# Second MoE matmul: the two parts of W2 side by side, one product of 512 columns in place of two of 256

## The chip, the cores and the metric

The kernel runs on one core of a Trainium2 chip. The metric is the device time of one execution in microseconds (us), lower is better. A profiled execution has two numbers: its device time, and the span of its trace, from the first recorded instruction to the last.

## The reference, cut to what matters

A cross attention is added to x, and then a mixture of experts: 4096 tokens of 256 features, 8 experts, 2 experts a token, at most C = round(2 · 4096 · 1.05 / 8) = 1075 tokens an expert. The change lies in the second product of each expert, `h @ W2 + b2`.

```python
x = x + xattn(layernorm(x), ctx_768, Wq, bq, Wk, bk, Wv, bv)
x = x + ffn(layernorm(x), Wg, W1, b1, W2, b2)

def ffn(x, Wg, W1, b1, W2, b2):          # E = 8 experts, D = 256, H = 1024, all float32
    gates = softmax(xf @ Wg.T)
    topw, topi = top_k(gates, 2)
    ...
    # buf[e]: the tokens of expert e, at most C = 1075
    h = gelu(einsum('ecd,edh->ech', buf, W1) + b1[:, None, :], approximate=False)
    y = einsum('ech,ehd->ecd', h, W2) + b2[:, None, :]
    ...
    # out[t]: the sum over the token's 2 experts of weight * y
```

## The kernel before

The first 100 us or so are the attention, the gates and the routing table. The rest, about 410 us, is the mixture of experts. It writes the rows x + attention to the output first, and each expert's result is then added into the output by an indirect DMA (a scatter with addition).

The 1075 slots of an expert make 9 tiles of at most 128 tokens; three tiles are a unit (`UT = 3`), three units an expert (`UE = 3`), 24 units in all, six in each of four passes (`BODY = 6`). The last tile of an expert has 52 rows. A unit's first product makes the hidden values, transposed: 8 chunks `c` of 128 hidden features by 384 tokens (308 in the third unit of an expert). Every factor is split into a high and a low part in the format float32r (`w1_hi`, `w1_lo`, `in_hi`, `in_lo`, `h_hi`, `h_lo`, `w2_hi`, `w2_lo`), and a product is the sum of three: high·high, high·low, low·high.

What each engine does for one unit:

- TensorE (PE): `up` makes chunk c in one of three banks `ps_up` (6 matmuls of 384 or 308 columns); `turn` transposes the gathered rows of a unit two ahead. `down` makes tile j of the second product in `ps_y[j]`, rows = tokens, 256 columns = features, from 8 chunks of 3 matmuls: `h_hi` against `w2_hi`, `h_hi` against `w2_lo`, `h_lo` against `w2_hi`. Here `h` is the stationary factor (loaded as weights), W2 the moving one. The units that come third in an expert, in the first three passes, take `down_across` instead: W2 is stationary there, and the result is turned back by PE (`turn_back`) into other banks. So 18 of 24 units are ordinary, and 6 are "across".
- ScalarE (ACT): `normalise` the gathered rows, `input_high`, `gelu` on each chunk, `w1_high` and `w2_high` for the next expert, and `scale`: `y_out` = `y_sum` times the gate.
- VectorE (DVE): `hidden_high` and `hidden_low` on each chunk, `input_low`, `w1_low` and `w2_low`, and `add_bias`: `y_sum` = bank + b2.
- GpSimd (POOL): per tile a `gather` for the unit four ahead (line 516) and the scatter of `y_out` (line 562). A scatter waits for the scatter before it to have landed (`y_added`), since two of them may add to the same row.

The order of the work is written out by hand (`step3` of each engine). In a step, PE does for c = 0..7: `up(u+1, c)`, then `down(u, c)`, three chunk products (j, c) at a time, so that tile 0 is finished in part 2, tile 1 in part 5, tile 2 in part 7. DVE adds the bias of tile 0 behind chunk 2, of tile 1 behind chunk 5, of tile 2 at the step's end; ACT scales behind that. An across unit's three tiles are all finished at the end of its step. In the last pass, the fourth and fifth unit do all of `down` first and then all of `up`.

The scatters' order and their waits, on POOL:

```python
pool.wait_ge(y_ready, tile + UT + 1)
pool.wait_ge(y_added, 16 * (tile + 2 * UT))
pool.indirect_dma_start(
    out[:, :], bass.IndirectOffsetOnAxis(ap=unit_token[0:n_rows, u, j:j + 1], axis=0),
    y_out[0:n_rows, u % 2, j, :], None, compute_op=ALU.add,
).then_inc(y_added, 16)
```

Of the kernel before, what the change touches and what calls it, by code (L numbers as in the profile page):

```python
# [20 lines left out]
P = 128  # L21
F32 = mybir.dt.float32
F32R = mybir.dt.float32r
# [3 lines left out]
ALU = mybir.AluOpType  # L27
# [14 lines left out]
def xattn_moe(nc, x, ctx, Wq, bq, Wk, bk, Wv, bv, Wg, W1, b1, W2, b2, out):  # L42
    B, S, D = x.shape
# [8 lines left out]
    HC = H // P  # L52
    CR = CD - P
    ST = -(-C // P)
    UT = 3
    UE = ST // UT
# [3 lines left out]
    UNITS = E * UE  # L60
    BODY = 2 * UE
# [18 lines left out]
    with ExitStack() as stack:  # L80
        def sb(name, shape, dt=F32):
            return stack.enter_context(nc.sbuf_tensor(name, shape, dt))

        def sem(name):
            return stack.enter_context(nc.semaphore(name))
# [8 lines left out]
        ps_up, ps_turn, ps_y = bank[0:3], bank[3:5], bank[5:8]  # L94
        ps_back = (ps_y[2], ps_turn[1], ps_turn[0])
# [8 lines left out]
        w1_raw = sb("w1_raw", [P, KD, H])  # L104
        w2_raw = sb("w2_raw", [P, HC, D])
        w1_hi, w1_lo = [sb("w1_hi0", [P, KD, H], F32R)], [sb("w1_lo0", [P, KD, H], F32R)]
        w2_hi, w2_lo = [sb("w2_hi0", [P, HC, D], F32R)], [sb("w2_lo0", [P, HC, D], F32R)]
        b2_wide = sb("b2_wide", [P, 2, D])
        trash_gelu = sb("trash_gelu", [P, 1])
        gathered = sb("gathered", [P, 3, UT, RW])  # L110
# [93 lines left out]
        gate_of = sb("gate_of", [P, 3, UT])  # L204
        w1_hi.append(sb("w1_hi1", [P, KD, H], F32R))
        w1_lo.append(sb("w1_lo1", [P, KD, H], F32R))
        w2_hi.append(sb("w2_hi1", [P, HC, D], F32R))
        w2_lo.append(sb("w2_lo1", [P, HC, D], F32R))
        in_hi = [sb(f"in_hi{i}", [P, KD, UT * P], F32R) for i in range(2)]
        in_lo = [sb(f"in_lo{i}", [P, KD, UT * P], F32R) for i in range(2)]  # L210
        h_f32 = sb("h_f32", [P, 3, UT * P])
# [1 line left out]
        h_lo = [sb(f"h_lo{i}", [P, HC, UT * P], F32R) for i in range(2)]  # L213
        yT = sb("yT", [P, KD, UT * P])
        y_sum = sb("y_sum", [P, UT, D])
        y_out = sb("y_out", [P, 2, UT, D])


# [46 lines left out]
        w1_hi_made, w1_lo_made, w2_hi_made, w2_lo_made = sem("w1_hi_made"), sem("w1_lo_made"), sem("w2_hi_made"), sem("w2_lo_made")  # L265
        rows_in = [sem(f"rows_in{i}") for i in range(3)]
        first_in = [sem(f"first_in{i}") for i in range(UT)]
        gelu_loaded = sem("gelu_loaded")
        unit_token_made, gate_copied = sem("unit_token_made"), sem("gate_copied")
        rows_normed = sem("rows_normed")  # L270
        turned, in_hi_made, in_lo_made = sem("turned"), sem("in_hi_made"), sem("in_lo_made")
# [2 lines left out]
        down_made, y_summed, y_ready, y_added = sem("down_made"), sem("y_summed"), sem("y_ready"), sem("y_added")  # L274
# [39 lines left out]
        def tile_rows(u, j):  # L314
            return LAST if u % UE == UE - 1 and j == UT - 1 else P
# [7 lines left out]
        def behind_across(it, u):  # L323

            return u % UE == 0 and not (it == UNITS // BODY - 1 and u >= UE)

        def is_across(u, last):

            return u % UE == UE - 1 and not last
# [241 lines left out]
        def _(act):  # L571
# [22 lines left out]
                act.copy(w1h[:, b], raw[:, b]).then_inc(w1_hi_made, 1)  # L594

            def w2_high(e, par, b):
                w2h, raw = (a[:].rearrange("p (b c) d -> p b (c d)", b=4) for a in (w2_hi[par], w2_raw))
                act.copy(w2h[:, b], raw[:, b]).then_inc(w2_hi_made, 1)

            def copy_counts(chunk):  # L600

# [9 lines left out]
            def step1(s):  # L611
# [47 lines left out]
                if s >= STEPS - 8:  # L659
                    i = s - (STEPS - 8)  # L660
                    if i == 0:
                        act.wait_ge(w1_in, 16)
                    if i == 4:
                        act.wait_ge(w2_in, 16)
                    (w1_high, w2_high)[i // 4](0, 0, i % 4)
# [55 lines left out]
            def step3(it, u, last):  # L721
# [27 lines left out]
                for c in range(HC):  # L749
                    if not last or u + 1 < BODY:  # L750
                        gelu(it, u + 1, c)
                    if 0 < c <= UT and (not last or u + 2 < BODY):
                        normalise(it, u + 2, c - 1)
                    if c % 2 == 1 and (not last or u < UE):

                        if u % UE == 0:
                            act.wait_ge(w1_in, 16 * (e + 2))
                            act.wait_ge(up_made, HC * unit + 1)
                            w1_high(e + 1, par, c // 2)
                        if u % UE == 1:  # L760
                            act.wait_ge(w2_in, 16 * (e + 2))
                            act.wait_ge(down_made, upto(UT * (unit - 1) + 1))
                            w2_high(e + 1, par, c // 2)
                    if c == 2:
                        scale(it, u, 0)
                    if c == 5 and (not last or u + 2 < BODY):
                        input_high(it, u + 2)
                    if c == 5:
                        scale(it, u, 1)
# [6 lines left out]
        def _(dve):  # L776
# [77 lines left out]
            n = 0  # L854
# [204 lines left out]
                dve.tensor_tensor(w1l[:, b], raw[:, b], w1h[:, b].bitcast(F32), ALU.subtract).then_inc(w1_lo_made, 1)  # L1059

            def w2_low(e, par, b):
                w2h, w2l, raw = (a[:].rearrange("p (b c) d -> p b (c d)", b=4) for a in (w2_hi[par], w2_lo[par], w2_raw))
                dve.wait_ge(w2_hi_made, 4 * e + b + 1)
                dve.tensor_tensor(w2l[:, b], raw[:, b], w2h[:, b].bitcast(F32), ALU.subtract).then_inc(w2_lo_made, 1)

            dve.wait_ge(hot_free, TOP_K * CHUNKS)
            then(dve.tensor_copy(table[:], ps_table[:, NT:2 * NT]))
# [5 lines left out]
            for b in range(4):  # L1073
                w2_low(0, 0, b)
# [23 lines left out]
            def add_bias(it, u, j, across=False):  # L1098
                unit, par, m = BODY * it + u, (u // UE) % 2, tile_rows(u, j)
                tile = UT * unit + j  # L1100
                if u % UE == 0 and j == 0:
                    dve.wait_ge(b2_in[par], 16 * (it + 1))
                dve.wait_ge(down_made, tile + 2)
                dve.wait_ge(y_ready, tile + 1)
                dve.tensor_tensor(y_sum[0:m, j], (ps_back if across else ps_y)[j][0:m, 0:D], b2_wide[0:m, par], ALU.add).then_inc(y_summed, 1)  # L1105

            input_low(0, 0)
            for c in range(HC):
# [7 lines left out]
            def step3(it, u, last):  # L1116
# [5 lines left out]
                if last and BODY - 4 < u < BODY - 1:  # L1122

                    for j in range(UT):
                        add_bias(it, u, j)
                late = is_across(u, last) or (last and BODY - 4 < u < BODY - 1)
                for c in range(HC):
                    if more:
                        hidden_high(it, u + 1, c)
                        if c:  # L1130
                            hidden_low(it, u + 1, c - 1)
                    if c % 2 == 1 and (not last or u < UE):
                        if u % UE == 0:
                            w1_low(e + 1, par, c // 2)
                        if u % UE == 1:
                            w2_low(e + 1, par, c // 2)
                    if c == 2 and not late:
                        add_bias(it, u, 0)
                    if c == 5 and not late:
                        add_bias(it, u, 1)  # L1140
                    if c == 6 and (not last or u + 2 < BODY):
                        input_low(it, u + 2)
# [12 lines left out]
        def _(pe):  # L1155
# [207 lines left out]
            def down(it, u, part):  # L1363
                unit, e, par = BODY * it + u, 2 * it + u // UE, (u // UE) % 2
                if u % UE == 0 and part == 0:
                    pe.wait_ge(w2_hi_made, 4 * e + 4)
                    pe.wait_ge(w2_lo_made, 4 * e + 4)
                for q in range(UT * part, UT * (part + 1)):
                    j, c = q // HC, q % HC
                    m = tile_rows(u, j)  # L1370
                    to = ps_y[j][0:m, 0:D]
                    if c == 0 and not behind_across(it, u):
                        pe.wait_ge(y_summed, UT * unit + j + 1)
                    elif c == 0 and j == UT - 1:
                        pe.wait_ge(y_summed, UT * unit + 1)
                    if j == 0:
                        pe.wait_ge(h_lo_made, HC * unit + c + 1)
                    hi, lo = (h[u % 2][:, c, j * P:j * P + m] for h in (h_hi, h_lo))
                    pe.matmul(to, hi, w2_hi[par][:, c, :], start=(c == 0), stop=False)  # L1379
                    pe.matmul(to, hi, w2_lo[par][:, c, :], start=False, stop=False)  # L1380
                    ins = pe.matmul(to, lo, w2_hi[par][:, c, :], start=False, stop=(c == HC - 1))  # L1381
                    if c == HC - 1:
                        ins.then_inc(down_made, 1)
# [97 lines left out]
```

## Time and profile before

| | us |
|---|---|
| time, median of 3 runs | 527.46 (526.78 to 529.58) |
| profiled execution, device time | 527.03 |
| its span | 525.3 |
| PE busy | 490.9 (93%) |
| PE weight loads (PEld) busy | 469.4 (89%) |
| VectorE busy | 311.7 (59%) |
| ScalarE busy | 288.3 (55%) |
| GpSimd busy | 259.2 (49%) |

Matmuls are pipelined: a matmul's own duration in the trace overlaps that of the next, so the distance from one start to the next is what it costs PE. The duration of a scatter row on POOL is the work of issuing it, not the time until the data have landed. A share of busy time is an average over stages; which engine sets the end has to be read from the waits.

### The profile page before, as it was taken

To read this page: it belongs to the slowest core of one execution; us is meant where nothing else is said; L and a number is where in the kernel's file an instruction comes from. 1 tells how busy PE (TensorE), PEld (TensorE's weight loads), DVE (VectorE), ACT (ScalarE), POOL (GpSimd) and SP (SyncE) were. 2 spreads that over 40 slices of the span, in tenths; PEclk is the share of its full clock that TensorE was granted. 3 is DMA by queue.
4 is the path that set the end of the run, shared out by engine and by line. 5 is a ranking of instruction groups with operands and counts; after the bars stand their busy time and mean duration, and the time that the engine had idled before them with its cause. 6 is when DMAs were issued, how large, how long until landed. Compare 5 with 4: busy or idle time off the path is not lost. (4 is left out here: it accounts for less than half of the span.)

```text
span 525.3 us, 9863 instructions
## 1 busy us (share of the span) xinstructions
PE 490.9 (93%) x3422; PEld 469.4 (89%) x3424; DVE 311.7 (59%) x845; ACT 288.3 (55%) x721; POOL 259.2 (49%) x310
## 2 busy tenths in 40 slices
PE   6987976999999999999999999999999999999990
PEld 4876854799999999999999999999999999999990
DVE  7568888476556664666466545665575556553440
ACT  3699993364645464645565555654655455534330
POOL 8456663644542645354454544464554465533332
PEclk9999975899999999999999999999999999999996
DMA  5867542261551255234434343444345233321221
GB/s 165 297 207 188 185 137 75 77 229 23 130 127 32 40 137 119 51 71 105 120 56 121 66 113 60 122 89 87 54 121 128 36 65 54 57 32 15 31 32 14
DMA packets 46322, 50.80 MB, mean 97 GB/s; under 512 B 10676, under 2 KB 42028, under 8 KB 46272
## 3 DMA queue, kind: packets, MB, share of 16 engines
q0 software_dynamic: 15040, 18.33, 21.4%
q1 hardware_dynamic: 29872, 31.32, 18.9%
q10 hardware_dynamic: 1360, 0.53, 0.4%
q8 instruction: 27, 0.44, 0.4%
q14 instruction: 23, 0.19, 0.1%
HBM read 32.41 MB, written 17.73 MB: 95 GB/s over the span
## 5 line engine op out<-in xcount | busy, mean ns | idle before, releaser
L562 POOL DMA_INDIRECT out_dram<-y_out,unit_token x72 | 120.9, 1679 | 189.0 <-issue 118.6
L696 ACT ACTIVATE h_f<-bank,b1T 128x384 f32<-128x384 f32 (+1 forms) x192 | 104.6, 554 | 100.2 <-PE bank L1360 99.4
L1091 DVE CAST h_hi<-h_f 128x384 fp32r<-128x384 f32 (+1 forms) x192 | 70.0, 365 | 149.4 <-ACT h_f L696 147.2
L1356 PE MATMUL bank<-in_hi,w_hi 128*128 128x384 f32 (+1 forms) x384 | 126.2, 329 | 0.1
L1360 PE MATMUL bank<-in_lo,w_hi 128*128 128x384 f32 (+1 forms) x384 | 125.3, 326 | 0.0
L1357 PE MATMUL bank<-in_hi,w_lo 128*128 128x384 f32 (+1 forms) x384 | 125.1, 326 | 0.0
L1379 PE MATMUL bank<-w_hi,h_hi 128*128 128x256 f32 (+1 forms) x432 | 123.1, 285 | 0.1
L1380 PE MATMUL bank<-w_lo,h_hi 128*128 128x256 f32 (+1 forms) x432 | 121.6, 282 | 0.0
L1381 PE MATMUL bank<-w_hi,h_lo 128*128 128x256 f32 (+1 forms) x432 | 121.6, 282 | 0.0
L1096 DVE TENSOR_TENSOR h_lo<-h_f,h_hi 128x384 fp32r<-128x384 f32 (+1 forms) x192 | 99.6, 523 | 0.0
L719 ACT ACTIVATE y_out<-y_sum,gate_of 128x256 f32<-128x256 f32 (+1 forms) x72 | 35.4, 508 | 85.4 <-issue 57.2
L516 POOL DMA_INDIRECT gathered<-rows_scratch,unit_token x63 | 65.9, 1046 | 30.8 <-issue 14.2
L1379 PEld LDWEIGHTS bank<-w_hi,h_hi 128*128 128x128 f32 (+1 forms) x432 | 80.4, 186 | 0.8 <-DVE h_lo L1096 0.3
L1380 PEld LDWEIGHTS bank<-w_lo,h_hi 128*128 128x128 f32 (+1 forms) x432 | 80.6, 187 | 0.1
L1381 PEld LDWEIGHTS bank<-w_hi,h_lo 128*128 128x128 f32 (+1 forms) x432 | 80.6, 187 | 0.0
L1356 PEld LDWEIGHTS bank<-in_hi,w_hi 128*128 128x128 f32 x384 | 72.4, 189 | 0.4 <-issue 0.4
L1357 PEld LDWEIGHTS bank<-in_hi,w_lo 128*128 128x128 f32 x384 | 72.5, 189 | 0.0
L1360 PEld LDWEIGHTS bank<-in_lo,w_hi 128*128 128x128 f32 x384 | 72.1, 188 | 0.3 <-DVE in_lo L1082 0.2
L680 ACT ACTIVATE gathered<-gathered 128x256 f32<-128x256 f32 (+1 forms) x69 | 40.9, 592 | 0.0
L1105 DVE TENSOR_TENSOR y_sum<-bank,b_wide 128x256 f32<-128x256 f32 (+1 forms) x72 | 28.9, 414 | 18.0 <-PE bank L1381 18.0
L1396 PE MATMUL bank<-h_hi,w_hi 128*128 128x308 f32 x96 | 29.8, 310 | 0.0
L1397 PE MATMUL bank<-h_hi,w_lo 128*128 128x308 f32 x96 | 29.3, 306 | 0.0
(175 smaller groups left out, 679.9 us busy)
## 6 DMA issues: line engine op xcount, KB each, us to landing
w_raw<-in_L_ffn_W_dram SPq DMA_DIRECT2D x16, 1024.0 KB, 6.0
out_dram<-x SPq DMA_DIRECT2D x16, 256.0 KB
rows_scratch<-x SPq DMA_DIRECT2D x16, 256.0 KB
x_sb<-in_x_dram SPq DMA_DIRECT2D x15, 256.0 KB, 3.1
out_dram<-y_out,unit_token POOLq DMA_INDIRECT x72, 3.9
b_wide<-in_L_ffn_b_dram SPq DMA_DIRECT2D x8, 128.0 KB, 3.0
gathered<-rows_scratch,unit_token POOLq DMA_INDIRECT x63, 2.9
wq_sb<-in_L_xattn_Wq_dram ACTq DMA_DIRECT2D x1, 256.0 KB, 3.5
```

What stands on the lines that cost most here:

```text
L516: pool.indirect_dma_start(gathered[0:n_rows, ring, j, :], None, rows_dram[:, :], bass.IndirectOffsetOnAxis(ap=unit_token[0:n_rows, index, ...
L562: pool.indirect_dma_start(out[:, :], bass.IndirectOffsetOnAxis(ap=unit_token[0:n_rows, u, j:j + 1], axis=0), y_out[0:n_rows, u % 2, j, :], ...
L680: act.activation(gathered[0:m, ring, j, 0:D], gathered[0:m, ring, j, 0:D], ACT.Identity, scale=gathered[0:m, ring, j, XW:XW + 1], bias=gat ...
L696: act.activation(h_f32[:, chunk % 3, 0:N], ps_up[chunk % 3][:, 0:N], ACT.Gelu, bias=cols(b1T, HC * e + c, 1)).then_inc(gelu_made, 1)
L1091: dve.tensor_copy(h_hi[u % 2][:, c, 0:N], h_f32[:, chunk % 3, 0:N]).then_inc(h_hi_made, 1)
L1096: dve.tensor_tensor(h_lo[u % 2][:, c, 0:N], h_f32[:, chunk % 3, 0:N], h_hi[u % 2][:, c, 0:N].bitcast(F32), ALU.subtract).then_inc(h_lo_mad ...
L1356: pe.matmul(to, w1_hi[par][:, k, cut], hi, start=(k == 0), stop=False)
L1357: pe.matmul(to, w1_lo[par][:, k, cut], hi, start=False, stop=False)
L1360: ins = pe.matmul(to, w1_hi[par][:, k, cut], lo, start=False, stop=(k == KD - 1))
L1379: pe.matmul(to, hi, w2_hi[par][:, c, :], start=(c == 0), stop=False)
L1380: pe.matmul(to, hi, w2_lo[par][:, c, :], start=False, stop=False)
L1381: ins = pe.matmul(to, lo, w2_hi[par][:, c, :], start=False, stop=(c == HC - 1))
```

## The change

The two parts of W2 are kept in one tile `w2_both` of [128, 8 chunks, 2, 256], high and low next to each other, in place of two tiles. In `down`, one matmul of 512 columns (a whole bank) replaces the two of 256 that had the same stationary `h_hi`: the left half of the bank collects `h_hi·w2_hi`, the right half `h_hi·w2_lo`. The matmul of `h_lo` against `w2_hi` adds to the left half as before. `add_bias` of an ordinary unit then takes two operations on VectorE: right half + b2 into a new tile `y_part`, then left half + `y_part` into `y_sum`, with a wait of VectorE for its own first operation (`y_parted`). The across units compute as before, out of slices of `w2_both`.

```diff
-        w2_hi, w2_lo = [sb("w2_hi0", [P, HC, D], F32R)], [sb("w2_lo0", [P, HC, D], F32R)]
+        w2_both = [sb("w2_both0", [P, HC, 2, D], F32R)]
...
+        w2_both.append(sb("w2_both1", [P, HC, 2, D], F32R))
+        w2_hi, w2_lo = [w[:, :, 0] for w in w2_both], [w[:, :, 1] for w in w2_both]
...
+        y_part = sb("y_part", [P, D])
...
+        def turned_units(it, u):
+
+            return min((BODY * it + u) // UE, 2 * (UNITS // BODY - 1))
...
             def w2_high(e, par, b):
-                w2h, raw = (a[:].rearrange("p (b c) d -> p b (c d)", b=4) for a in (w2_hi[par], w2_raw))
-                act.copy(w2h[:, b], raw[:, b]).then_inc(w2_hi_made, 1)
+                two = slice(2 * b, 2 * b + 2)
+                act.copy(w2_hi[par][:, two], w2_raw[:, two]).then_inc(w2_hi_made, 1)
...
-                dve.tensor_tensor(y_sum[0:m, j], (ps_back if across else ps_y)[j][0:m, 0:D], b2_wide[0:m, par], ALU.add).then_inc(y_summed, 1)
+                if across:
+                    dve.tensor_tensor(y_sum[0:m, j], ps_back[j][0:m, 0:D], b2_wide[0:m, par], ALU.add).then_inc(y_summed, 1)
+                else:
+                    dve.wait_ge(y_summed, UT + tile)
+                    dve.tensor_tensor(y_part[0:m], ps_y[j][0:m, D:2 * D], b2_wide[0:m, par], ALU.add).then_inc(y_parted, 1)
+                    dve.wait_ge(y_parted, tile - UT * turned_units(it, u) + 1)
+                    dve.tensor_tensor(y_sum[0:m, j], ps_y[j][0:m, 0:D], y_part[0:m], ALU.add).then_inc(y_summed, 1)
...
-                    pe.matmul(to, hi, w2_hi[par][:, c, :], start=(c == 0), stop=False)
-                    pe.matmul(to, hi, w2_lo[par][:, c, :], start=False, stop=False)
+                    pe.matmul(ps_y[j][0:m, :], hi, w2_both[par][:, c].rearrange("p n d -> p (n d)"), start=(c == 0), stop=False)
                     ins = pe.matmul(to, lo, w2_hi[par][:, c, :], start=False, stop=(c == HC - 1))
```

On PE, one part of `down` (three chunk products, behind a chunk of `up`) stands in the program of before like this:

```order
L1379 MATMUL bank<-w_hi,h_hi 128x256
L1380 MATMUL bank<-w_lo,h_hi 128x256
L1381 MATMUL bank<-w_hi,h_lo 128x256
L1379 MATMUL bank<-w_hi,h_hi 128x256
L1380 MATMUL bank<-w_lo,h_hi 128x256
L1381 MATMUL bank<-w_hi,h_lo 128x256
```

and in the changed one like this:

```order
L1391 MATMUL bank<-w_both,h_hi 128x512
L1392 MATMUL bank<-w_both,h_lo 128x256
L1391 MATMUL bank<-w_both,h_hi 128x512
L1392 MATMUL bank<-w_both,h_lo 128x256
L1391 MATMUL bank<-w_both,h_hi 128x512
```

Nothing else moves on PE: 432 matmuls of 256 columns and 432 weight loads go, and 432 matmuls have 512 columns in place of 256.

On VectorE, around the add of tile 0 of an ordinary unit, between the chunks of the next unit (`h_hi`, `h_lo`) and the low part of the next expert's W2 (`w_lo`, line 1064), stands before:

```order
L1091 CAST h_hi<-h_f 128x308 [waits gelu_made]
L1096 TENSOR_TENSOR h_lo<-h_f,h_hi 128x308 [waits h_hi_made]
L1105 TENSOR_TENSOR y_sum<-bank,b_wide 128x256 [waits y_ready,down_made]
L1091 CAST h_hi<-h_f 128x308 [waits gelu_made]
L1096 TENSOR_TENSOR h_lo<-h_f,h_hi 128x308 [waits h_hi_made]
L1064 TENSOR_TENSOR w_lo<-w_raw,w_hi 128x512 [waits w2_hi_made]
```

and in the changed kernel:

```order
L1097 CAST h_hi<-h_f 128x308 [waits gelu_made]
L1102 TENSOR_TENSOR h_lo<-h_f,h_hi 128x308 [waits h_hi_made]
L1115 TENSOR_TENSOR y_part<-bank,b_wide 128x256 [waits y_summed,y_ready,down_made]
L1117 TENSOR_TENSOR y_sum<-bank,y_part 128x256 [waits y_parted]
L1097 CAST h_hi<-h_f 128x308 [waits gelu_made]
L1102 TENSOR_TENSOR h_lo<-h_f,h_hi 128x308 [waits h_hi_made]
L1070 TENSOR_TENSOR w_both<-w_raw,w_both 128x2x256 [waits w2_hi_made]
```

One add has become two, at the same place; the second waits for the first. This holds for 54 tiles (18 ordinary units of three); the 18 tiles of the across units keep one add.

## Rows read from the trace of the kernel before

**Rows 1.** Busy us (instructions) by engine in the first and last of six stretches.

```profile
core 0: us, PE busy (x) PEld busy (x) DVE busy (x) ACT busy (x) POOL busy (x), PEclk, DMA share, GB/s
140.00:200.00 60.00, 60.00 (x429) 59.24 (x428) 35.56 (x88) 32.70 (x69) 28.66 (x23) 1.00 0.38 78
...
440.00:500.00 60.00, 59.90 (x443) 59.03 (x442) 29.58 (x75) 27.43 (x56) 25.49 (x18) 1.00 0.27 34
```

**Rows 2.** The chain that ended last: start us, us, what.

```profile
513.42 1.55 DMA out_dram<-y_out,unit_token
514.98 2.82 issue
517.79 2.03 POOLq L80
```

**Rows 3.** Scatters on POOL, in order of time: start, us, idle before, releaser.

```profile
262.36 1.61 POOL L562 DMA_INDIRECT out_dram<-y_out,unit_token  x1 [1.82 <-issue]
...
267.55 1.61 POOL L562 DMA_INDIRECT out_dram<-y_out,unit_token  x1 [1.40 <-ACT y_out L719]
...
369.35 1.60 POOL L562 DMA_INDIRECT out_dram<-y_out,unit_token  x1 [2.94 <-ACT y_out L719]
...
415.16 1.60 POOL L562 DMA_INDIRECT out_dram<-y_out,unit_token  x1 [3.07 <-issue]
...
420.28 1.60 POOL L562 DMA_INDIRECT out_dram<-y_out,unit_token  x1 [0.31 <-ACT y_out L719]
...
518.05 1.78 POOL L562 DMA_INDIRECT out_dram<-y_out,unit_token  x1 [3.07 <-issue]
```

**Rows 4.** The same scatters from 420 us to the end, together.

```profile
L562 POOL DMA_INDIRECT out_dram<-y_out,unit_token x21: 1552/1596/2007, 420.3 to 518.0; - x21
...
DMA to landing us min/median/max: 3.7/3.9/5.2
```

**Rows 5.** `scale` on ACT: across units end (x3), and the very last tile.

```profile
367.98 1.31 ACT L719 ACTIVATE y_out<-y_sum,gate_of 128x256 f32<-128x256 f32 x3 [1.92 <-DVE y_sum L1105]
418.64 1.31 ACT L719 ACTIVATE y_out<-y_sum,gate_of 128x256 f32<-128x256 f32 x3 [1.77 <-DMA out_dram<-y_out,unit_token]
...
511.89 0.51 ACT L719 ACTIVATE y_out<-y_sum,gate_of 52x256 f32<-52x256 f32 x1 [2.29 <-DMA out_dram<-y_out,unit_token]
```

**Rows 6.** Matmuls on PE at ends of unmixed runs: start, us, line, columns.

```profile
477.26 0.34 PE L1356 MATMUL bank<-in_hi,w_hi 128*128 128x384 f32 x1
482.29 0.34 PE L1360 MATMUL bank<-in_lo,w_hi 128*128 128x384 f32 x1
495.88 0.31 PE L1356 MATMUL bank<-in_hi,w_hi 128*128 128x308 f32 x1
502.61 0.28 PE L1379 MATMUL bank<-w_hi,h_hi 128*128 128x256 f32 x1
511.05 0.28 PE L1381 MATMUL bank<-w_hi,h_lo 128*52 128x256 f32 x1
```

**Rows 7.** Groups of the page: count, busy us, mean ns, idle before.

```profile
L1379 PE MATMUL bank<-w_hi,h_hi 128*128 128x256 f32 (+1 forms) x432 | 123.1, 285 | 0.1
...
L1380 PEld LDWEIGHTS bank<-w_lo,h_hi 128*128 128x128 f32 (+1 forms) x432 | 80.6, 187 | 0.1
L1096 DVE TENSOR_TENSOR h_lo<-h_f,h_hi 128x384 fp32r<-128x384 f32 (+1 forms) x192 | 99.6, 523 | 0.0
...
L1105 DVE TENSOR_TENSOR y_sum<-bank,b_wide 128x256 f32<-128x256 f32 (+1 forms) x72 | 28.9, 414 | 18.0 <-PE bank L1381 18.0
```

**Rows 8.** VectorE: three adds of an across unit, back to back.

```profile
316.44 1.07 DVE L1105 TENSOR_TENSOR y_sum<-bank,b_wide 128x256 f32<-128x256 f32 x3
```

**Rows 9.** Two gelus on ACT, queued behind the scale of a third tile.

```profile
285.18 0.91 ACT L696 ACTIVATE h_f<-bank,b1T 128x308 f32<-128x308 f32 x2
```

**Rows 10.** Chunks of `up` on PE around it, three banks in turn.

```profile
282.34 0.31 PE L1356 MATMUL bank<-in_hi,w_hi 128*128 128x308 f32 x1
...
288.10 0.31 PE L1356 MATMUL bank<-in_hi,w_hi 128*128 128x308 f32 x1
```

More of the change, by code:

```diff
@@ L206, in xattn_moe @@
         w1_lo.append(sb("w1_lo1", [P, KD, H], F32R))
-        w2_hi.append(sb("w2_hi1", [P, HC, D], F32R))
-        w2_lo.append(sb("w2_lo1", [P, HC, D], F32R))
+        w2_both.append(sb("w2_both1", [P, HC, 2, D], F32R))
+        w2_hi, w2_lo = [w[:, :, 0] for w in w2_both], [w[:, :, 1] for w in w2_both]
         in_hi = [sb(f"in_hi{i}", [P, KD, UT * P], F32R) for i in range(2)]
@@ L268, in xattn_moe @@
         gelu_loaded = sem("gelu_loaded")
+        y_parted = sem("y_parted")
         unit_token_made, gate_copied = sem("unit_token_made"), sem("gate_copied")
@@ L1061, in w2_low @@
             def w2_low(e, par, b):
-                w2h, w2l, raw = (a[:].rearrange("p (b c) d -> p b (c d)", b=4) for a in (w2_hi[par], w2_lo[par], w2_raw))
+                two = slice(2 * b, 2 * b + 2)
                 dve.wait_ge(w2_hi_made, 4 * e + b + 1)
-                dve.tensor_tensor(w2l[:, b], raw[:, b], w2h[:, b].bitcast(F32), ALU.subtract).then_inc(w2_lo_made, 1)
+                dve.tensor_tensor(w2_lo[par][:, two], w2_raw[:, two], w2_hi[par][:, two].bitcast(F32), ALU.subtract).then_inc(w2_lo_made, 1)
             dve.wait_ge(hot_free, TOP_K * CHUNKS)
```

## The prediction

> **What bounds the kernel now.** I read the stretches first. From 140 to 200 us PE is busy 60.00 of 60 us, and from 440 to 500 us still 59.90 [rows 1], so within the mixture of experts PE sets the pace; VectorE and ScalarE have some 40% of the time free. Then the chain that ended last, which says something else: its last pieces are not PE but a scatter into the output, the waiting around it and the closing instructions [rows 2]. So I followed the scatters on POOL [rows 3]. Each waits until the one before has landed, which takes 3.7 to 5.2 us from its issue, median 3.9 [rows 4], and from 420.28 us to 518.05 us there are 21 of them [rows 3, 4]: 97.77 us over 20 intervals is 4.89 us each, about one landing time plus the work to start the next. They run as a closed chain. The last tile is a good witness: its scale ends at 511.89 + 0.51 = 512.40 us [rows 5], its scatter starts at 518.05 us. PE could finish 5.6 us later and the end would stay where it is.
>
> Where does the chain hang on PE, then? Where an across unit ends. Its three tiles come out together, and the first of their scatters starts soon after its scale: at 369.35 us behind 367.98 + 0.51 = 368.49, that is 0.86 us later, and at 420.28 us behind 419.15, 1.13 us later [rows 3, 5]. After 420.28 there is no such point. So the reader is to see two machines: PE, which sets the start of the scatter at 420.28 us, and the chain of scatters, which sets everything from there to the end. **A gain on PE reaches the end only as far as it moves that scatter.** The two machines are also nearly equally fast. One expert takes PE 418.64 − 367.98 = 50.66 us [rows 5]; the nine scatters take 420.28 − 369.35 = 50.93 us, of which at most 1.13 − 0.86 = 0.27 us came from the chain rather than from PE.
>
> **What the change does on PE.** It removes 432 matmuls of 256 columns with their weight loads, and makes 432 others [rows 7] 512 columns wide. What a matmul costs I read from unmixed runs [rows 6], start to start:
>
> - 384 columns: (482.29 − 477.26) us over 29 = 173.5 ns
> - 308 columns: (502.61 − 495.88) us over 48 = 140.2 ns
> - 256 columns: (511.05 − 502.61) us over 71 = 118.9 ns
>
> The granted clock is 1.00 in these stretches [rows 1], 2.4 GHz. At one column a cycle, 256 columns are 106.7 ns and 384 are 160.0 ns; so about 12.2 and 13.5 ns of each matmul are not columns. No row shows 512 columns in this format. Bounds: in proportion to the 256 row it takes 2 × 118.9 = 237.8 ns, a saving of nothing; with columns alone it takes 213.3 ns, a saving of 24.5 ns for each pair. Between them lie the line through the 256 and 384 rows, 173.5 + 54.6 = 228.1 ns (saving 9.7), the line through 308 and 384, 229.6 ns (8.2), and the fixed 12.2 ns on top of 213.3, 225.5 ns (12.3). I take 9 ns, by the two lines, as 384 is the row nearest to 512. That the 308 and 384 rows lie below proportion (143.2 and 178.4 ns) speaks against nothing at all.
>
> Sum on PE: 432 × 9 ns = 3.9 us. But before the scatter at 420.28 us stand the first three passes with 12 ordinary units of 24 pairs: 288 × 9 ns = 2.6 us. The 1.3 us of the last pass lie beside the closed chain and are worth nothing. Of the 2.6 us, the last expert's share (2 units, 0.43 us) is more than the 0.27 us that the chain leaves there, so I take off 0.2: 2.4 us.
>
> The row of 118.9 ns can be set against a rule. The Trainium skill, "TensorE: Matmul & The Clock Gate", section "Back-to-back issue gap", gives N / 2.4 + 2.5 ns for a warm matmul: 109 ns at 256 columns, which the row of 118.9 does not bear out, and 215.8 ns at 512, by which each pair would save 22 ns and PE 9.5 us.
>
> **What it adds on VectorE.** 54 tiles get a second add of 128x256. One alone is 414 ns [rows 7]; back to back they come (1.07 − 0.42) / 2 = 0.33 us apart [rows 8]. So 18 us more for VectorE over the kernel, beside some 24 us free in every 60 [rows 1]. The wait for its own first add has a model: the low part of h waits for the high part just so, and VectorE idles 0.0 us ahead of it [rows 7]. I cost it at nothing, at most another 0.4 us. What stands behind it: the next chunk's `h_hi` on VectorE, and `scale` on ACT, which is queued ahead of a gelu, for which PE waits before it writes that bank again. The tightest place that I found: the gelu of the chunk begun at 282.34 us starts at 285.18 us, late, behind the scale of a third tile, and ends about 285.64 [rows 9]; PE writes that bank again three chunks later, at 288.10 us [rows 10]. That is 2.4 us of cover against 0.33 to 0.75 us of delay. The scatters of ordinary tiles run behind the chain, so a later `y_sum` is hidden there, and the tiles that start the chain anew are across tiles with one add, as before.
>
> The high and low parts of W2 are made by as many operations of as many elements, only with another stride: nothing.
>
> **Sum.** 527.03 us, the profiled execution's own time, less 2.4 is 524.6; that execution is 0.4 us below the median of the runs, which by the same sum would come to 525.1. I say 524.8 us. Half a per cent, 2.6 us, is about what a measurement of this kernel can tell from no change, so the forecast lies on that border.
>
> **The rivals.**
>
> 1. *The whole saving shows, and more of it: beside 512 columns the weight load vanishes.* A weight load's row is 187 ns [rows 7]; 384 columns (160 ns) are shorter than that, 512 (213 ns) are longer, so the 12 to 13 ns could go altogether. A pair would save up to 24.5 ns, 0.59 us a unit, 1.18 us an expert. Against it: the part that is not columns does not shrink from 256 to 384. The scatters then cap it: in the second expert the scatters stand 5.19 us apart where PE last sets one (262.36 to 267.55 [rows 3]), some 0.3 us above the chain's mean, and in the last expert 0.27 us are left. 7.1 us less 0.9 for each of these two is about 5.3: 521.7 us. By the 215.8 ns of the Trainium skill's section above it would be about 522 us.
> 2. *The chain keeps the end.* The landing times vary from 3.7 to 5.2 us and more under the loads of weights. Half a microsecond more in the nine scatters before 420 us, and the last expert's start is the chain's and not PE's; with this in two experts 1.0 to 1.3 us are left: about 526 us. For it: 50.93 us of scatters against 50.66 us of PE.
> 3. *The change does nothing for PE.* Columns are all that counts, a pair costs 237.8 ns as before: 527 us. Against it only the 5 ns by which the 384 row lies below proportion.
> 4. *Slower.* The two adds with the wait between them hold ACT, gelu and then the bank of `up`. It decides from 2.4 us of delay on: at 3 us each of 18 ordinary units would lose 0.6 us, 10.8 in all, 524.6 + 10.8 = 535 us. Against it the 0.0 us ahead of `h_lo` [rows 7].
>
> **How the numbers follow.** The forecast 0.54, rival 1 0.10, rival 2 0.15, rival 3 0.13, rival 4 0.06, the rest for a state of the scatters that I do not see. The range reaches from rival 1 to rival 3: 521.8 to 527.4 us. Faster by over half a per cent is rival 1 and somewhat over half of the forecast: 0.42. Slower is rival 4 and a little of the rest: 0.08. Within half a per cent: 0.50.
>
> **What would show it.** In the changed profile: 512 columns to the next start in 225 to 230 ns; PE still busy throughout; an expert of PE about 0.4 us shorter; the scatter that stood at 420.28 us at about 418; from there to the end the same 105 us, with the last tile's scale further ahead of its scatter; two adds on VectorE 0.33 us apart. The prediction is wrong if 512 columns cost over 235 or under 220 ns, if PE begins to wait for gelu, or if the chain of scatters after its last start from PE grows or shrinks by more than a microsecond.

## The result, and the profile after

The changed kernel takes 533.8 us (533.18 to 535.77, six runs) against 526.81 (526.57 to 529.58) for the kernel before, run beside it: a ratio of 1.0127, 95% interval 1.0109 to 1.0145. It is slower by some 7 us, where 524.8 us was forecast and 527.4 was the top of the range. Its profiled execution took 533.47 us, its span is 531.6.

The stretches of [rows 1], from the changed kernel, with the same columns:

```profile
140.00:200.00 60.00, 59.23 (x364) 54.95 (x363) 37.82 (x96) 31.48 (x66) 26.39 (x22) 1.00 0.35 76
440.00:500.00 60.00, 58.85 (x345) 52.51 (x344) 36.37 (x93) 27.06 (x56) 25.80 (x19) 1.00 0.28 37
```

PE is no longer busy throughout: 0.77 and 1.15 us are missing, at an unchanged granted clock of 1.00. VectorE has more work, but it still has over 20 us of 60 free. The groups that answer to [rows 7], the transposes (`turn`) behind them, and then the second add:

```profile
L1391 PE MATMUL bank<-w_both,h_hi 128*128 128x512 f32 (+1 forms) x432 | 158.2, 398 | 0.4 <-DVE h_lo L1102 0.4
...
L1115 DVE TENSOR_TENSOR y_part<-bank,b_wide 128x256 f32<-128x256 f32 (+1 forms) x54 | 22.5, 417 | 14.0 <-PE bank L1392 14.0
...
L1353 PE MATMUL bank<-ident,gathered 128*128 128x128 f32 x138 | 22.0, 279 | 5.4 <-ACT gathered L686 5.2
```

```profile
L1117 DVE TENSOR_TENSOR y_sum<-bank,y_part 128x256 f32<-128x256 f32 (+1 forms) x54 | 22.9, 424 | 1.9
```

PE's idle time does not stand ahead of the products that were changed. It stands ahead of `turn`, the transposes of a later unit's rows, which the diff does not touch: 5.2 us, ended by ScalarE's `normalise` (`gathered`). The waits say the same. First PE's, then those of its weight loads, from 110 to 520 us (total us, times, longest); in the kernel before PE has no wait there:

```profile
PE bank L1353 <- ACT gathered L686: 5.0, 7, 0.8
PE bank L1391 <- DVE h_lo L1102: 0.4, 1, 0.4
```

```profile
PEld bank L1353 <- ACT gathered L686: 7.6, 10, 1.0
...
PEld bank L1372 <- DVE in_lo L1088: 1.9, 8, 0.3
```

So PE waits some 0.7 us an expert at the transposes (5.0 us in seven waits), and a smaller wait is for `in_lo`, the low part of a unit's input. The scales where an across unit ends, and of the very last tile, answer to [rows 5]:

```profile
372.30 1.31 ACT L725 ACTIVATE y_out<-y_sum,gate_of 128x256 f32<-128x256 f32 x3 [1.77 <-DVE y_sum L1112]
424.24 1.31 ACT L725 ACTIVATE y_out<-y_sum,gate_of 128x256 f32<-128x256 f32 x3 [1.77 <-DVE y_sum L1112]
...
518.63 0.51 ACT L725 ACTIVATE y_out<-y_sum,gate_of 52x256 f32<-52x256 f32 x1 [2.28 <-DVE y_sum L1117]
```

An expert takes PE 424.24 − 372.30 = 51.94 us, 1.28 more than the 50.66 before. The scatters answer to [rows 3]:

```profile
425.61 1.60 POOL L568 DMA_INDIRECT out_dram<-y_out,unit_token  x1 [4.20 <-ACT y_out L725]
...
499.31 1.55 POOL L568 DMA_INDIRECT out_dram<-y_out,unit_token  x1 [3.70 <-ACT y_out L725]
...
514.40 1.55 POOL L568 DMA_INDIRECT out_dram<-y_out,unit_token  x1 [4.59 <-ACT y_out L725]
519.59 1.55 POOL L568 DMA_INDIRECT out_dram<-y_out,unit_token  x1 [3.63 <-ACT y_out L725]
524.40 1.78 POOL L568 DMA_INDIRECT out_dram<-y_out,unit_token  x1 [3.26 <-issue]
```

The scatter that stood at 420.28 us stands at 425.61, 5.33 later; the very last at 524.40 instead of 518.05, 6.35 later, which is the growth of the span, 6.3. So 5.3 us were lost before the last expert, and 1.0 behind it: the scatters at 499.31, 514.40 and 519.59 wait for a `y_out`, so PE reaches into the chain of scatters there.

**Where the wait comes from.** One step of the changed kernel, with third units' chunks of 308 columns, begins on PE at 284.85 us. First PE at its start and at the transposes in its middle, then VectorE, then ScalarE:

```profile
284.85 0.30 PE L1368 MATMUL bank<-in_hi,w_hi 128*128 128x308 f32 x1
...
293.25 0.30 PE L1372 MATMUL bank<-in_lo,w_hi 128*128 128x308 f32 x1
294.33 0.87 PE L1353 MATMUL bank<-ident,gathered 128*128 128x128 f32 x6 [0.78 <-ACT gathered L686]
```

```profile
284.67 0.85 DVE L1088 TENSOR_TENSOR in_lo<-bank,in_hi 128x308 fp32r<-128x308 f32 x2
...
287.32 0.41 DVE L1115 TENSOR_TENSOR y_part<-bank,b_wide 128x256 f32<-128x256 f32 x1
287.76 0.42 DVE L1117 TENSOR_TENSOR y_sum<-bank,y_part 128x256 f32<-128x256 f32 x1
289.31 0.77 DVE L1097 CAST h_hi<-h_f 128x308 fp32r<-128x308 f32 x2 [1.13 <-ACT h_f L702]
...
291.88 0.42 DVE L1115 TENSOR_TENSOR y_part<-bank,b_wide 128x256 f32<-128x256 f32 x1
292.33 0.43 DVE L1117 TENSOR_TENSOR y_sum<-bank,y_part 128x256 f32<-128x256 f32 x1
```

```profile
292.87 0.51 ACT L725 ACTIVATE y_out<-y_sum,gate_of 128x256 f32<-128x256 f32 x1 [1.34 <-issue]
293.29 0.50 ACT L702 ACTIVATE h_f<-bank,b1T 128x308 f32<-128x308 f32 x1
293.69 0.59 ACT L686 ACTIVATE gathered<-gathered 128x256 f32<-128x256 f32 x1
```

And the same place before, where the step begins at 282.34 us [rows 10]: VectorE, ScalarE, PE.

```profile
281.59 0.86 DVE L1082 TENSOR_TENSOR in_lo<-bank,in_hi 128x308 fp32r<-128x308 f32 x2
...
284.24 0.42 DVE L1105 TENSOR_TENSOR y_sum<-bank,b_wide 128x256 f32<-128x256 f32 x1
285.78 0.66 DVE L1091 CAST h_hi<-h_f 128x308 fp32r<-128x308 f32 x2 [1.13 <-ACT h_f L696]
...
288.52 0.42 DVE L1105 TENSOR_TENSOR y_sum<-bank,b_wide 128x256 f32<-128x256 f32 x1
```

```profile
289.04 0.51 ACT L719 ACTIVATE y_out<-y_sum,gate_of 128x256 f32<-128x256 f32 x1 [0.70 <-issue]
289.46 0.50 ACT L696 ACTIVATE h_f<-bank,b1T 128x308 f32<-128x308 f32 x1
289.86 0.59 ACT L680 ACTIVATE gathered<-gathered 128x256 f32<-128x256 f32 x1
```

```profile
290.88 0.82 PE L1341 MATMUL bank<-ident,gathered 128*128 128x128 f32 x6
```

Read both against the step's start. A result's cover is the time by which it is ready before it is needed. Before, the third `normalise` ends at 289.86 + 0.59 = 290.45 us, 0.43 us ahead of its transposes; less the 0.05 us that the trace shows between the two at the least, the cover is 0.38. (In the seven such steps of that trace the distance is 0.21 to 0.44 us, so elsewhere the cover is as little as 0.16.) It is last in a row of ScalarE's queue: `scale` of tile 0, a gelu, `normalise`, each begun as the one ahead ends. And `scale` waits, by its code, for VectorE's `y_sum` of tile 0: it starts 0.10 us behind its end before and 0.11 us after, though the profile names no releaser.

| us behind the step's start | before | after | later by |
|---|---|---|---|
| `in_lo` begins | −0.75 | −0.18 | 0.57 |
| `y_sum` of the third tile of the unit ahead begins | 1.90 | 2.91 | 1.01 |
| the next `h_hi` begins | 3.44 | 4.46 | 1.02 |
| `y_sum` of tile 0 ends | 6.60 | 7.91 | 1.31 |
| the third `normalise` ends | 8.11 | 9.43 | 1.32 |
| transposes begin | 8.54 | 9.48 | 0.94 |

The second adds of three tiles add up: tile 1 of the unit ahead stands before `in_lo` (0.57 us), its tile 2 before the first `h_hi` (0.44 to 0.45 more), tile 0 is the last (0.3 more). VectorE does have idle time in between, 1.13 us before that `h_hi`, but it absorbs nothing: it is a wait for the gelu, and the gelu stands on ScalarE behind the `scale` of the same tile, so behind VectorE's own `y_sum` [rows 9]. From the end of that `y_sum` to `h_hi` it is 285.78 − 284.66 = 1.12 us before and 289.31 − 288.18 = 1.13 after. The delay goes round from VectorE to ScalarE and back, and PE gets what is over the cover: 1.32 − 0.38 = 0.94 us. (The 0.78 us of the row count from the recorded end of the product ahead, which overlaps what follows; from start to start a product of 308 columns is 0.14 us [rows 6], and 294.33 − 293.25 − 0.14 is 0.94.) These waits come once an expert, in the step that makes its third unit's chunks; with 308 columns these are the shortest.

In sum, PE came 5.33 us later to the last expert where one add would have made it 2.35 us earlier (below): 7.7 us in six experts, 1.3 each. Some 0.8 to 0.9 of it are this wait; the rest is the wait for `in_lo` and smaller ones at other units' transposes.

### The profile page after: what moved, and what is told of

It is laid out like the page before. It is cut to its first block and busy times, and to the rows that moved or that the text cites. A ratio compares the mean times of both kernels' runs of the same rounds, so it can differ in the third digit from the quotient of the medians.

```text
span 531.6 us, 9063 instructions
## 1 busy us (share of the span) xinstructions
PE 492.2 (93%) x2992; PEld 445.3 (84%) x2992; DVE 332.0 (62%) x899; ACT 286.1 (54%) x721; POOL 258.4 (49%) x310
## 5 line engine op out<-in xcount | busy, mean ns | idle before, releaser
L1391 PE MATMUL bank<-w_both,h_hi 128*128 128x512 f32 (+1 forms) x432 | 158.2, 398 | 0.4 <-DVE h_lo L1102 0.4
L1097 DVE CAST h_hi<-h_f 128x384 fp32r<-128x384 f32 (+1 forms) x192 | 68.6, 359 | 137.4 <-ACT h_f L702 136.0
L1392 PE MATMUL bank<-w_both,h_lo 128*128 128x256 f32 (+1 forms) x432 | 121.1, 280 | 0.0
L1391 PEld LDWEIGHTS bank<-w_both,h_hi 128*128 128x128 f32 (+1 forms) x432 | 80.0, 185 | 15.4 <-DVE h_lo L1102 0.9
L1392 PEld LDWEIGHTS bank<-w_both,h_lo 128*128 128x128 f32 (+1 forms) x432 | 80.5, 186 | 0.1
L1115 DVE TENSOR_TENSOR y_part<-bank,b_wide 128x256 f32<-128x256 f32 (+1 forms) x54 | 22.5, 417 | 14.0 <-PE bank L1392 14.0
L1407 PE MATMUL bank<-h_hi,w_both 128*128 128x308 f32 x96 | 29.7, 309 | 0.0
L1408 PE MATMUL bank<-h_hi,w_both 128*128 128x308 f32 x96 | 29.3, 305 | 0.0
L1409 PE MATMUL bank<-h_lo,w_both 128*128 128x308 f32 x96 | 29.2, 304 | 0.0
L1353 PE MATMUL bank<-ident,gathered 128*128 128x128 f32 x138 | 22.0, 279 | 5.4 <-ACT gathered L686 5.2
```

The lines of the kernel that those rows point to most:

```text
L1097: dve.tensor_copy(h_hi[u % 2][:, c, 0:N], h_f32[:, chunk % 3, 0:N]).then_inc(h_hi_made, 1)
L1391: pe.matmul(ps_y[j][0:m, :], hi, w2_both[par][:, c].rearrange("p n d -> p (n d)"), start=(c == 0), stop=False)
```

## The experiments

Each was timed beside the kernel before on the same chip. Ratios are to it.

**One add for all tiles**, with the matmul of the change; the right half of the bank is left out of the result (here and in the next edit the code is shortened):

```diff
-    y_part = ps_y[j][:, D:2 * D] + b2      # and a wait for it
-    y_sum = ps_y[j][:, 0:D] + y_part
+    y_sum = ps_y[j][:, 0:D] + b2
```

> The changed kernel with one add per tile as before: the right half of the bank (h_hi against w2_lo) is made by the 512-column matmul but left out of the result. Theory A (the second add and its wait on VectorE hold ScalarE's scale, behind it normalise, and so the transposes that PE does in the middle of a step): the waits of 0.8 to 0.9 us ahead of seven groups of transposes go, and what is left is the gain on PE, 238 - 231 = 7 ns for each of 288 pairs ahead of the last scatter that PE sets, 2.0 us: about 524.8 us against 526.8 of the kernel before, ratio 0.996. Theory B (the wide matmul, which fills a whole bank, costs PE the time itself): 533 us as in the changed kernel, ratio 1.012.

524.38 us, 0.9944 (0.9924 to 0.9964). This is the forecast's sum, without what was costed at nothing. The scatter set by PE and the last one:

```profile
417.93 1.59 POOL L568 DMA_INDIRECT out_dram<-y_out,unit_token  x1 [1.40 <-ACT y_out L725]
...
515.26 1.78 POOL L568 DMA_INDIRECT out_dram<-y_out,unit_token  x1 [3.09 <-issue]
```

417.93 is 2.35 us ahead of before, where 2.4 were forecast, and from there to the last are 97.33 us, as before 97.77. So the matmul and the two machines come out as forecast, and the 9.4 us up to 533.8 come with the second add.

**Two adds with the matmuls of before** (the first add's result is not used):

```diff
-    y_sum = ps_y[j][:, 0:D] + b2
+    y_part = ps_y[j][:, 0:D] + b2          # and a wait for it
+    y_sum = ps_y[j][:, 0:D] + b2
```

> The kernel before, with its matmuls of 256 columns, and a second add per ordinary tile with the wait between the two (the first one's result is not used). Theory A: it loses what the changed kernel loses and lacks its gain of 7 ns a pair: about 0.9 us at the transposes and 0.4 us at the low part of the input per expert, 6 experts: 526.8 + 8 = 534 to 535 us, ratio 1.015. Theory B: no change, 527 us.

534.85 us, 1.0143 (1.0121 to 1.0165). The adds alone cost 8 us, so the loss does not need the wide matmul. That it was 9.4 us with the wide one is hardly more than the intervals allow. PE does get to its transposes sooner with it, and `normalise` ends 0.14 to 0.40 us ahead of them with one add, against 0.21 to 0.44 before; what that costs, no run shows apart. The weight loads wait at the same place:

```profile
PEld bank L1353 <- ACT gathered L686: 6.4, 8, 0.9
```

**The changed kernel with `scale` of tile 0 one chunk later on ScalarE**, behind the third `normalise`:

```diff
-                    if c == 2:
+                    if c == 3:
                         scale(it, u, 0)
```

> The changed kernel, with ScalarE's scale of a unit's first tile put behind the third normalise (chunk 3 in place of chunk 2), so that the rows to be transposed no longer wait for the adds. Theory A: the waits ahead of the transposes go (5.3 us before the last scatter that PE sets); the short waits for the low part of the input stay (about 0.4 us an expert, 2.4 us), the gain of 2.0 us shows: about 527.5 us, ratio 1.001. Theory B: 533 us, ratio 1.012.

527.53 us, 1.0007 (0.9985 to 1.0028). One place in a queue gives back 6.3 us of the 9.4, though VectorE has the same work. The waits for `gathered` are gone. What is left stands behind the weight loads' other wait, which has grown from 1.9 us to 3.0:

```profile
PEld bank L1372 <- DVE in_lo L1088: 3.0, 11, 0.6
```

**The control: the same edit in the kernel before.**

> The kernel before with the same move of the scale, as a control. Theory A: PE waited nowhere for normalise, so nothing: 526.8 us within 0.3%. A rival by which the queue on ScalarE costs every kernel something: 525 us or less.

526.71 us, 0.9988 (0.9972 to 1.0004): the place is worth nothing where nothing waits. So the gain above is of the wait, not of the order in itself.

**Both queues: also `input_low` ahead of tile 1's adds**, so `in_lo` waits for them no more:

```diff
 # VectorE
-                    if c == 5 and not late:
-                        add_bias(it, u, 1)
                     if c == 6 and (not last or u + 2 < BODY):
                         input_low(it, u + 2)
+                    if c == 6 and not late:
+                        add_bias(it, u, 1)
 # ScalarE, besides the edit above
-                    if c == 5:
+                    if c == 7:
                         scale(it, u, 1)
```

> The changed kernel, with ScalarE's scale of tile 0 behind the third normalise (chunk 3), its scale of tile 1 at chunk 7, and VectorE's two adds of tile 1 behind the low part of the input (chunk 6) in place of ahead of it. Theory A, in full (both places where PE waits lie behind the adds in a queue, the transposes by way of ScalarE, the input's low part on VectorE itself): neither wait is left, the gain of 2.0 us shows: 524.8 us, ratio 0.996, faster than both kernels. If the short waits at the step's start have another cause (ScalarE's scale of tile 2): about 527 us as in the run that moved only the scale of tile 0.

525.15 us, 0.9966 (0.9952 to 0.998): faster than both kernels, with both waits gone. Some 0.8 us stay to 524.38; the intervals of the two ratios overlap, so it is the profiles that carry what follows. In them the last scatter starts 1.03 us later than with one add, at 516.29 us, and this shows first at a scatter in the last pass, of tile 61; here, and then in the kernel with one add:

```profile
467.99 1.56 POOL L568 DMA_INDIRECT out_dram<-y_out,unit_token  x1 [3.88 <-ACT y_out L725]
```

```profile
466.86 1.81 POOL L568 DMA_INDIRECT out_dram<-y_out,unit_token  x1 [2.85 <-DMA out_dram<-y_out,unit_token]
```

With one add it waits for the scatter ahead of it, here for its own `y_out`, whose scale was moved two chunks later: the closed chain is opened.

**Two adds for some tiles only**: for tile 0 alone, then for tiles 1 and 2 alone.

```diff
+                elif j not in (0,):          # then: not in (1, 2); shortened
+                    y_sum = ps_y[j][:, 0:D] + b2
...
```

> The changed kernel with the two adds for the first tile of each ordinary unit alone; the other two tiles have one add, and there the right half of the bank is left out of the result. Sum theory (every second add between the backlog of VectorE at a step's end and the transposes of the next step pushes by 0.43 us, three of them, against a cover of 0.35 us): one push of 0.43 leaves about 0.15 us of wait for each expert, 526.8 - 2.0 + 1 = 525.8 us, ratio 0.998. Rival (only the add for which the scale ahead of the third normalise waits directly counts): all the loss at the transposes stays, 0.9 us an expert: about 530 us.

> The changed kernel with the two adds for the second and third tile of each ordinary unit; the first tile has one add, and there the right half is left out of the result. Sum theory: two pushes, 0.86 us less the cover of 0.35 leave 0.5 us at the transposes and the 0.4 us at the input's low part, for six experts: 526.8 - 2.0 + 5.4 = 530 us, ratio 1.006. Rival (only the first tile's add counts): 525 us, but for the 0.4 us an expert at the input's low part 527 us.

526.93 us, 1.0008 (0.9991 to 1.0026), and 530.11 us, 1.006 (1.0046 to 1.0074). Over the 524.38 with one add these are 2.6 and 5.7 us, together 8.3 of 9.4. Neither group's adds do it alone. For tile 0 the expectation was too low, 1 us over one add where it is 2.6: in all seven steps its `normalise` now ends just ahead of the transposes (0.05 to 0.06 us), where with one add for all tiles 0.14 to 0.40 us are left. First with tile 0, then with tiles 1 and 2:

```profile
PEld bank L1355 <- ACT gathered L686: 3.2, 11, 0.5
```

```profile
PEld bank L1355 <- ACT gathered L686: 3.7, 7, 0.6
PEld bank L1374 <- DVE in_lo L1088: 2.9, 10, 0.5
```

Tile 1's adds stand right ahead of `input_low`, and with them come ten waits for `in_lo`; with tile 0's there is one, of 0.4 us.

**The later places, but not in the last pass**, whose scatters were held to be a chain that PE cannot delay (the diff is against the run with both queues changed):

```diff
-                    if c == 3:
+                    if c == (2 if last else 3):
                         scale(it, u, 0)
...
-                    if c == 7:
+                    if c == (5 if last else 7):
                         scale(it, u, 1)
 # and VectorE's adds of tile 1 in the last pass at their old place
```

> The changed kernel with the moves of the run before (two adds of tile 1 behind the input's low part, scales of tiles 0 and 1 later), but in the last pass at their old places. There, in the run with all moves, the scatter of the second tile of the 21st unit waited for its scale, 467.99 us in place of about 466.86, and the end came 1.0 us later than with one add. Closed-chain theory (from 418 us on only the scatters set the end; PE's waits in the last pass cost nothing, a late scale costs all of it): 525.15 less 1.0, about 524.2 us, ratio 0.995. Rival (PE still sets the end, the waits for the input's low part in the last pass come back, 0.4 us each): 525.2 to 526 us.

525.8 us, 0.9994 (0.9976 to 1.0011). The expectation missed; its rival, PE still sets the end, holds. In the last pass PE waits again, and the chain does not hide it:

```profile
PE bank L1355 <- ACT gathered L686: 0.7, 1, 0.7
PE bank L1393 <- DVE h_lo L1102: 0.4, 1, 0.4
```

```profile
491.98 1.55 POOL L568 DMA_INDIRECT out_dram<-y_out,unit_token  x1 [3.70 <-ACT y_out L725]
...
507.39 1.55 POOL L568 DMA_INDIRECT out_dram<-y_out,unit_token  x1 [4.67 <-ACT y_out L725]
512.54 1.55 POOL L568 DMA_INDIRECT out_dram<-y_out,unit_token  x1 [3.60 <-ACT y_out L725]
```

Three scatters wait for `y_out`, at the places where the changed kernel's did. What the chain of the last pass has to spare is little.

**The control for both queues: the later places in the kernel before.**

> The kernel before, with one add and the old matmuls, and all three moves (scales of tiles 0 and 1 and the add of tile 1 later), as the control for the run with the moves in the changed kernel. If the moves only give cover and the gain of that run is the wide matmul's: no gain, and the late scale of the 21st unit costs up to 1 us: 526.5 to 527.5 us, ratio 1.000 to 1.002. If the moves themselves are the gain: 525 us.

527.02 us, 1.002 (1.0008 to 1.0031): with one add the later places gain nothing, and cost a little.

**The later places everywhere but in one step of the last pass**, that of tile 61 (again against the run with both queues changed):

```diff
-                    if c == 7:
+                    if c == (5 if last and u == 2 else 7):
                         scale(it, u, 1)
 # and VectorE's adds of tile 1 at their old place in that step
```

> The changed kernel with all three moves, but the add and the scale of tile 1 at their old places in one step, that of the 21st unit (the third of the last pass), behind which PE does the next unit's second product first and needs the input's low part 9 us later. The run with moves nowhere in the last pass brought PE's waits back there, and its scatters of the 23rd and 24th unit waited for PE; with all moves only the one scatter of the 21st unit's second tile came late, by 0.8 to 1.1 us. Theory: nothing is late here, 525.15 - 0.8 = 524.3 us, ratio 0.995. If that scatter was not what cost: 525.2 us.

524.38 us, 0.9954 (0.9935 to 0.9973). It computes everything, is faster than the kernel before and takes what the kernel with one add takes. Against the 525.15 us above, the intervals overlap. The scatter of tile 61 waits for the one ahead again, and the last starts at 515.39 us instead of 516.29:

```profile
467.33 1.82 POOL L568 DMA_INDIRECT out_dram<-y_out,unit_token  x1 [3.10 <-DMA out_dram<-y_out,unit_token]
...
515.39 1.78 POOL L568 DMA_INDIRECT out_dram<-y_out,unit_token  x1 [3.12 <-issue]
```

## Why the prediction was wrong

**The step that failed** is the price of the second add: "I cost it at nothing, at most another 0.4 us", with "The tightest place that I found", the bank of `up` with 2.4 us of cover. A tighter place was there in the trace of before. The text named what stands behind the add, "`scale` on ACT, which is queued ahead of a gelu", and followed the gelu to its bank; behind that gelu in the same queue is a `normalise`, and its cover was 0.38 us and less. The delay was not one add's either (0.33 to 0.75 us) but that of three tiles, 1.32 us, since what idle time VectorE has between them is itself a wait for the adds, by way of `scale` and gelu. "Some 24 us free in every 60" was no cover.

**Rival 4** had the right mechanism, slower by adds that hold ScalarE and so PE, and 0.06 for a chance. Its point of decision was wrong, 2.4 us of delay where 0.38 decide, and its place: the transposes, not the bank of `up`. That its 535 us lie close to the measured 533.8 is luck: it took 0.6 us in each of 18 units, where the trace has some 1.3 us in each expert.

The Trainium skill, "Perfetto Trace Analysis", section "Tensor Engine Instruction (MATMUL, LD_WEIGHTS)", says that the queues of ScalarE, VectorE and GpSimd are strictly in order. The trace agrees: `normalise` starts at 293.69 us, behind `scale` at 292.87 and a gelu at 293.29, and the edit of one place removed the wait.

**The matmul: right.** 24 products of 512 columns and 23 of 256, of the unit's last tile alone:

```profile
509.11 0.39 PE L1391 MATMUL bank<-w_both,h_hi 128*128 128x512 f32 x1
...
517.34 0.28 PE L1392 MATMUL bank<-w_both,h_lo 128*52 128x256 f32 x1
```

8.23 us less 23 × 118.9 ns [rows 6] over 24 are 229.0 ns, where 228 to 230 were forecast, and a pair saves 8.8 ns against 9. At one column a cycle of 2.4 GHz, as the prediction reckons, this is 15.7 ns over the columns, not 12.2: what is not columns does not vanish beside the weight load, as rival 1 had it, and rival 3's nothing is out as well. By the rule of the Trainium skill, "TensorE: Matmul & The Clock Gate", section "Back-to-back issue gap", it would have been 215.8; the trace does not agree for these products, each with a weight load of its own.

**The two machines: right without the waits**, 2.35 us of a forecast 2.4 with one add, so rival 2's chain did not keep it. **"From there to the end the same 105 us": wrong by 1.0 in the changed kernel.** It was read from the last tile, with 5.6 us to spare. Tiles ahead of it have less, and PE's waits of the last pass reach them; the 525.8 us above show the same. "After 420.28 there is no such point" was a misreading: in the kernel before two later scatters already wait for a `y_out`, whose scales end at 459.03 and 472.91 us, 0.49 and 0.59 us ahead.

```profile
459.52 1.60 POOL L562 DMA_INDIRECT out_dram<-y_out,unit_token  x1 [1.73 <-ACT y_out L719]
...
473.50 1.80 POOL L562 DMA_INDIRECT out_dram<-y_out,unit_token  x1 [3.18 <-ACT y_out L719]
```

**Two adds 0.33 us apart: too short.** 287.32 to 287.76 and 291.88 to 292.33 are 0.44 and 0.45 us, and all 54 pairs are 0.44 to 0.46. The model was a bad one: "the low part of h waits for the high part just so" does not hold, for `hidden_low` follows the `hidden_high` of the next chunk, and its own high part is a chunk older (`hidden_low(it, u + 1, c - 1)` in the code). That pair overlaps; the two adds do not. Nor does it show as idle time, of which the second add has 1.9 us in 54; it is the overlap that is lost. This 0.1 us a tile is the small part of the miss.

## What to carry to other kernels

An engine with 40% of its time free can be behind exactly where its results are wanted, so cost an added instruction where it stands: follow every instruction behind it in its queue, and behind each queue that waits for it, until an engine that never waits, and take the smallest cover of all of them, not the first that looks tight. Add the delays up, and take an idle time for cover only if what ends it does not itself wait for the late work. When such a wait appears, look first for what the engine needs next in the queue of the late one: here moving three calls made a change of +1.3% into −0.3%, and into −0.5% where one step of the last pass kept its order.

## What the runs showed of the hardware that was not expected

- A product of 512 columns in float32r with its own weight load, between products of 256, takes 229.0 ns start to start. Reckoned at one column a cycle of 2.4 GHz it has 15.7 ns over the columns, a 384 row 13.5, a 308 row 11.9, a 256 row 12.2 [rows 6]: the part that is not columns is largest for the widest.
- Two adds on VectorE that depend on each other come 0.44 to 0.46 us apart, against 0.33 for independent ones [rows 8].
